# Attention scores of two heads in the two halves of the array's rows, with changes to the routing and to layer 1

**Trace summary.** How to read it: one execution, slowest core, us unless ns; L and a number is a source line. 1 busy time by engine, 2 the same in 40 slices (tenths; PEclk the granted TensorE clock), 3 DMA queues, 4 the chain that set the end, 5 groups by cost and what they waited for, 6 DMA issues and landing times. The chain is left out here.

```text
span 1944.7 us, 42808 instructions
## 1 busy us (share of the span) xinstructions
PE 1594.6 (82%) x12584; PEld 1117.4 (57%) x12585; DVE 1146.1 (59%) x3797; ACT 897.2 (46%) x2117; POOL 579.6 (30%) x830
## 2 busy tenths in 40 slices
PE   0789889977999949998994888888875958888887
PEld 0556656643344437777993566566654736666665
DVE  3677777744556433424442777777761246777774
ACT  0466666642444424334552554555541314455554
POOL 0011111111444336551222234444532013333431
PEclk9999999987999969998997787888886978999999
DMA  6422233319930000001224433333301324434542
GB/s 224 98 67 66 65 73 74 77 29 290 290 111 1 1 1 32 25 32 52 62 62 129 97 89 88 87 86 82 85 14 55 117 68 92 93 82 98 103 84 50
DMA packets 213918, 162.06 MB, mean 83 GB/s; under 512 B 21981, under 2 KB 196927, under 8 KB 213414
## 3 DMA queue, kind: packets, MB, share of 16 engines
q1 hardware_dynamic: 197360, 134.01, 26.9%
q0 software_dynamic: 10496, 19.31, 4.1%
q10 hardware_dynamic: 5942, 7.24, 1.1%
HBM read 69.11 MB, written 92.80 MB: 83 GB/s over the span
## 5 line engine op out<-in xcount | busy, mean ns | idle before, releaser
L472 ACT ACTIVATE prob<-T 128x384 f32<-128x384 f32 (+1 forms) x768 | 364.2, 525 | 129.7 <-PE T L291 95.2
L250 PE MATMUL S<-tri,ident_b 128*128 128x256 bf16 x512 | 152.1, 297 | 100.8 <-DMA stack<-parts_dram 58.4
L574 DVE TENSOR_REDUCE rowmax<-S 128x1 f32<-128x128 f32 x512 | 144.5, 282 | 135.2 <-PE S L269 132.4
L575 DVE TENSOR_REDUCE rowmax<-S 128x1 f32<-128x256 f32 x512 | 211.2, 412 | 0.0
L577 DVE TENSOR_REDUCE rowmax<-S 128x2 f32<-128x512 f32 x256 | 164.5, 684 | 51.9 <-PE S L273 51.9
L313 PE MATMUL O<-prob,vaug 128*32 128x256 f32 (+1 forms) x3072 | 187.6, 364 | 1.4 <-ACT prob L472 1.4
L696 POOL TENSOR_TENSOR X<-X,gated 128x256 f32<-128x256 f32 (+1 forms) x48 | 35.2, 732 | 412.4 <-DVE gated L637 411.2
L250 PE MATMUL T<-tri,ident_b 128*128 128x256 bf16 x512 | 148.8, 291 | 2.7 <-DMA stack<-shift 1.8
L269 PE MATMUL S<-stack 65*128 65x256 bf16 x512 | 150.8, 294 | 0.0
L289 PE MATMUL T<-stack 128*128 128x256 bf16 x512 | 147.9, 289 | 0.0
L460 ACT ACTIVATE oTn<-O 128x256 f32<-128x256 f32 x192 | 73.4, 382 | 147.9 <-PE O L313 147.0
(11 more groups left out here) (404 smaller groups left out, 3964.2 us busy)
## 6 DMA issues: line engine op xcount, KB each, us to landing
stack<-parts_dram SPq DMA_DIRECT2D x192, 192.0 KB, 4.2
parts_dram<-parts SPq DMA_DIRECT2D x96, 192.0 KB, 2.3
sparse_x<-zeros SPq DMA_DIRECT2D x1, 16896.0 KB, 61.8
sparse_y<-zeros SPq DMA_DIRECT2D x1, 16896.0 KB, 121.9
parts_dram<-parts SPq DMA_DIRECT2D x96, 128.0 KB, 1.9
parts_dram<-parts SPq DMA_DIRECT2D x96, 64.0 KB, 1.6
prob<-sparse_x SPq DMA_DIRECT2D x72, 64.0 KB, 1.8
sparse_y<-prob POOLq DMA_DIRECT2D x72, 64.0 KB, 1.8
```

Source lines behind the costliest of these rows:

```text
L250: pe.matmul(bank[:, 0:384].rearrange("p (a c) -> p a c", a=3)[:, 0:3:2, :], m.ident_b[:, :], m.tri2[:, tri, :, :], start=True, stop=False, ...
L472: act.activation(m.prob[:, h % PRING, 0:W], m.T[h % 2][:, 0:W], ACT.Exp, scale=scale)\
L574: dve.tensor_reduce(m.rowmax[:, 0, h:h + 1], S[:, 0:128], AX.X, ALU.max)
L575: r = dve.tensor_reduce(m.rowmax[:, 1, h:h + 1], S[:, 128:384], AX.X, ALU.max)
```

**Starting point.**

| | before |
|---|---|
| median of 3 runs | 1947.42 us (1944.39 to 1958.82) |
| profiled execution | 1947.08 us, span 1944.7 us, mean granted clock 0.916 |
| TensorE busy (PE) | 1594.6 us, 82%, 12584 instructions |
| TensorE weight loads (PEld) | 1117.4 us, 57% |
| VectorE (DVE) | 1146.1 us, 59% |
| ScalarE (ACT) | 897.2 us, 46% |
| GpSimd (POOL) | 579.6 us, 30% |

**Task.**

```python
xn = _layernorm(x, axis=-1)
s = _L0_attn_ref(xn, ...)            # 16 heads of 8 dims, softmax, no mask
g = _silu(_L0_ffn_ref(xn, ...))      # SwiGLU
x = x + s * g
s = _L1_attn_ref(xn, ...)            # recurrence along the tokens
g = _silu(_L1_ffn_ref(xn, ...))      # 8 experts, all computed, two gated per token
s = _L2_attn_ref(xn, ...)            # 16 heads, latent keys, causal
g = _silu(_L2_ffn_ref(xn, ...))      # u + 2 shared experts + best 2 of 8 routed experts
s = _L3_attn_ref(xn, ...)            # 16 heads, rotary, causal
g = _silu(_L3_ffn_ref(xn, ...))      # best 2 of 8 experts with capacity
```

**Change tried.** Heads of a pair take rows 0 to 63 and 64 to 127 of the stacks. The stacks hold eight slots in place of sixteen, and heads are ordered so that one half of a stack is contiguous in DRAM; each half is read by four transfers in place of two. The two heads' matmuls alternate, and a pair waits for both readers of the pair before it. In the routing, the transposes of the normalized tokens (beside those of the rescaled ones) and of the gates are gone; the routed experts' biases are added in the sparse stage by VectorE, and the shared ones by one bf16 product; counting is done in bf16; the statistics are taken one group earlier. In layer 1 two experts' first products of 64 rows stand in the two halves of the array's rows, with their bias moved to the activation, and the decoder's bias is one bf16 product.

```diff
+HALF_ARRAY = 64
+ORDER = [8 * a + 2 * j + r for a in range(2) for r in range(2) for j in range(4)]
+def head_rows(h, count):
+    r = h % 2
+    return slice(HALF_ARRAY * r, HALF_ARRAY * r + count), HEADS // 4 * (h // 8) + h % 8 // 2
...
                         for o in range(2):
-                            sp.dma_start(m.stack[o][u][0:ROWS, hs:hs + HEADS // 2, :].rearrange("p h n -> p (h n)"),
-                                         m.parts_dram[u, o].rearrange("s d x -> (s d) x")[:, width * half:width * (half + 1)])\
-                              .then_inc(stacks_in[half].sem, 16)
+                            for r in range(2):
+                                at, first = HALF_ARRAY * r, width * (2 * half + r)
+                                sp.dma_start(m.stack[o][u][at:at + ROWS, slots, :].rearrange("p h n -> p (h n)"),
+                                             m.parts_dram[u, o].rearrange("s d x -> (s d) x")[:, first:first + width])\
+                                  .then_inc(stacks_in[half].sem, 16)
...
-            def scores(t, b, u, h):
-                if h % 8 == 0:
-                    pe.wait_ge(stacks_in[h // 8].sem, stacks_in[h // 8].at(b, "half"))
-                if h >= 2:
-                    pe.wait_ge(max_dve.sem, max_dve.at(b, f"h{h - 2}"))
...
+            def scores(b, u, pair):
+                if pair % 4 == 0:
+                    pe.wait_ge(stacks_in[pair // 4].sem, stacks_in[pair // 4].at(b, "half"))
+                if pair:
+                    pe.wait_ge(max_dve.sem, max_dve.at(b, f"h{2 * pair - 1}"))
+                elif exists(b - 1):
+                    pe.wait_ge(max_dve.sem, max_dve.at(b - 1, f"h{HEADS - 1}"))
                 if causal:
-                    score_mask(S, 0)
...
+                    for i in range(2):
+                        score_mask(m.S[i], 0)
+                for k in range(TT):
+                    for i in range(2):
+                        at, slot = head_rows(2 * pair + i, ROWS)
+                        rows, cols = m.stack[0][u][at, slot, P * k:P * k + P], m.stack[1][u][at, slot, :]
+                        if causal:
+                            out, cols = (m.S[i][:, 128:384], cols) if k else (m.S[i][:, 0:128], cols[:, 0:128])
+                            mm = pe.matmul(out, rows, cols, start=False, stop=(k == TT - 1), skip_group_check=True)
+                        else:
+                            mm = pe.matmul(m.S[i][:, N * k:N * k + N], rows, cols, start=True, stop=True)
...
+            def scoresT(b, u, pair):
+                if pair:
+                    pe.wait_ge(exp_act.sem, exp_act.at(b, f"h{2 * pair - 1}"))
...
+                        at, slot = head_rows(2 * pair + i, HALF_ARRAY)
...
             def biases(b, u):
-                for k in range(G):
-                    mm = pe.matmul(m.F[u][:, P * k:P * k + P], w.gT[u][:, P * k:P * k + P], w.b2x[:, :],
-                                   start=False, stop=True, skip_group_check=True)
+                pe.matmul(m.F[u][:, :].rearrange("p (k c) -> p k c", k=G), w.ones_b,
+                          w.b2_parts.unsqueeze(1).broadcast_to([P, G, P]),
+                          start=False, stop=True, skip_group_check=True).then_inc(out_pe.sem, 1)
...
-                for k in range(G):
-                    mm = pe.transpose(m.M[0:K, P * k:P * k + P], w.weight[u][:, k, :], m.ident[:, :])
...
-                                mm = pe.transpose(m.M[:, P * k:P * k + P], w.xn[q][:, k, :], m.ident[:, :])
+                                mm = pe.transpose(m.M[:, P * k:P * k + P], w.xr[q][:, k, :], m.ident[:, :])
...
-                                mm = pe.transpose(m.O[:, P * k:P * k + P], w.xr[q][:, k, :], m.ident[:, :])
...
-                    dve.tensor_copy(w.y_out[r], OUT[q][:, 0:P]).then_inc(y_dve.sem, 1)
+                    dve.tensor_tensor(w.y_out[r], OUT[q][:, 0:P],
+                                      w.b2_all[:, bass.ds(e, 1), :].rearrange("p a n -> p (a n)"), ALU.add)\
+                       .then_inc(y_dve.sem, 1)
...
-                pe.matmul(HB[e % 2][:, :], w.We1[:, e, :], w.contT[b % 2], start=True, stop=True).then_inc(in_pe.sem, 1)
+                for i in range(2):
+                    pe.matmul(HB[i][:, :], w.We1[C * i:C * i + C, pair, :], w.contT[b % 2][C * i:C * i + C, :],
+                              start=True, stop=True).then_inc(in_pe.sem, 1)
...
-    act.activation(w.hid[e % 4], HB[e % 2][:, :], ACT.Relu).then_inc(relu_act.sem, 1)
+    act.activation(w.hid[e % 4], HB[e % 2][:, :], ACT.Relu, bias=w.be1[:, e:e + 1]).then_inc(relu_act.sem, 1)
...
-        self.stack = [[sb(f"stack{o}{u}", [P, HEADS, N], BF16) for u in range(2)] for o in range(2)]
+        self.stack = [[sb(f"stack{o}{u}", [P, HEADS // 2, N], BF16) for u in range(2)] for o in range(2)]
```

More of the change, by code:

```diff
@@ L147, in attention_layer @@
         split = turn_new + (2 if rope else 1)
-        stacks_in = [Steps(sem(f"stacks_in{i}"), ["half"], 16 * 2) for i in range(2)]
+        stacks_in = [Steps(sem(f"stacks_in{i}"), ["half"], 16 * 4) for i in range(2)]
         v_act = Steps(sem("v_act"), "v")
@@ L201, in send_shifts @@
                 sp.wait_ge(shift_act.sem, shift_act.at(b, f"half{half}"))
-                hs = HEADS // 2 * half
                 for r in range(2):
-                    sp.dma_start(m.stack[0][u][SHIFT_ROW + r:SHIFT_ROW + r + 1, hs:hs + HEADS // 2, :],
+                    row = HALF_ARRAY * r + ROWS
+                    sp.dma_start(m.stack[0][u][row:row + 2, 4 * half:4 * half + 4, :],
                                  m.shift[half][8 * r:8 * r + 8, :]).then_inc(shift_in[half].sem, 16)
@@ L276, in scoresT @@
[L276 to L286, removed]
-                if causal:
[L288 to L296, removed]
+            def scores(b, u, pair):
[5 more added lines that the diff above has]
+                    pe.wait_ge(max_dve.sem, max_dve.at(b - 1, f"h{HEADS - 1}"))
+                if causal:
+                    for i in range(2):
[9 more added lines that the diff above has]
+                            mm = pe.matmul(m.S[i][:, N * k:N * k + N], rows, cols, start=True, stop=True)
+                        if k == TT - 1:
+                            mm.then_inc(score_pe.sem, 1)
@@ new lines, in scoresT @@
+            def scoresT(b, u, pair):
+                if pair % 4 == 0:
+                    pe.wait_ge(shift_in[pair // 4].sem, shift_in[pair // 4].at(b, "half"))
+                if pair:
+                    pe.wait_ge(exp_act.sem, exp_act.at(b, f"h{2 * pair - 1}"))
+                elif exists(b - 1):
+                    pe.wait_ge(exp_act.sem, exp_act.at(b - 1, f"h{HEADS - 1}"))
+                if causal:
+                    for i in range(2):
+                        score_mask(m.T[i], 1)
+                for k in range(TT):
+                    for i in range(2):
+                        at, slot = head_rows(2 * pair + i, HALF_ARRAY)
+                        rows, cols = m.stack[0][u][at, slot, :], m.stack[1][u][at, slot, P * k:P * k + P]
+                        if causal:
+                            out, rows = (m.T[i][:, 256:384], rows[:, 128:256]) if k else (m.T[i][:, 0:256], rows)
+                            mm = pe.matmul(out, cols, rows, start=False, stop=(k == TT - 1), skip_group_check=True)
+                        else:
+                            mm = pe.matmul(m.T[i][:, N * k:N * k + N], cols, rows, start=True, stop=True)
+                        if k == TT - 1:
+                            mm.then_inc(scoreT_pe.sem, 1)
@@ L339, in body @@
                         if b is not None and 0 <= pair < HEADS // 2:
-                            scores(t, b, u, 2 * pair)
-                            scores(t, b, u, 2 * pair + 1)
+                            scores(b, u, pair)
                     for b, half in ((cur, 1), (nxt, 0)):
@@ L582, in body @@
                                 hs = HEADS // 2 * half
-                                high, both = m.maxparts[:, half, :, 0:8], m.rowmax[:, :, hs:hs + 8]
+                                parts = m.maxparts[:, half, :, :].rearrange("p k (r i j) -> p k r i j", r=2, i=2)
+                                high, low = parts[:, :, :, 0, :], parts[:, :, :, 1, :]
+                                both = m.rowmax[:, :, hs:hs + 8].rearrange("p k (r j) -> p k r j", r=2)
                                 dve.wait_ge(max_dve.sem, max_dve.at(b, f"h{h}"))
@@ L588, in body @@
                                 dve.wait_ge(shift_dve.sem, shift_dve.at(b, f"high{half}"))
-                                dve.tensor_tensor(m.maxparts[:, half, :, 8:16], both, high, ALU.subtract)\
+                                dve.tensor_tensor(low, both, high, ALU.subtract)\
                                    .then_inc(shift_dve.sem, 1)
@@ L719, in route_layer @@
         PAIRS = B * TT // G
-        ln_dve = Steps(sem("ln_dve"), [f"{x}{k}" for x in ("stats", "mean", "xn", "xr") for k in range(G)])
```

(112 more changed lines are left out.)

214 lines of the change are left out of this document (104 added, 110 removed).

**Outcome.** Slower: a run takes 0.99% more time than it did.

The changed kernel takes 1967.6 us (median of 17 runs, 1959.8 to 1974.38); the kernel before took 1946.39 us beside it (17 runs). The ratio is 1.0099 (95% interval 1.0081 to 1.0118): 1% slower. The profiled execution has a span of 1972.0 us against 1944.7 us, and a mean granted clock of 0.881 against 0.916.

The account below looks back on a forecast made before the run. It took attention to be held by TensorE and the ping-pong of two score banks with VectorE and ScalarE. Gains of 28, 21, 19 and 14 us summed to 82 us, so 1865 us, range 1795 to 1925.

Parts of the forecast that it names:

- 28 us of gain in layer 0: Layer 0 attention: half of at most 56 us, which is 4 x 0.11 us in each of 128 slices.
- 21 in the causal layers: Two causal attention layers: a quarter of 84 us, which is 0.33 us in 256 slices.
- 19 in layer 1: Layer 1: two thirds of 29 us, from halving 128 passes of 0.61 us, some 0.16 of it drain.
- 14 in the routing: Routing: 14 of 16 us, by estimate 2 us in eight groups, from eight transposes and four fp32 bias products fewer.
- The two halves of the rows overlap: Attention: products of two heads with at most 64 rows run together, as 16 column-quarter value matmuls do in 1.06 us.
- Half of the paired columns' time is freed: Attention: overlap frees at most 56 us in layer 0, and 84 us from 768 paired columns a head in causal layers.
- The clock of layer 0 was left at its old level: Layer 0: no clock change was forecast; the clock was named only for the last causal layer, at 0.94.
- The wait of a pair for both readers: Attention: a pair waits for both earlier maxima or exponentials, so not all of the gain ends on the path.
- The sentence on how it could end slower: Attention: paired waits stall TensorE 0.25 us in each of 384 slices; 2010 us if halves don't overlap; slower had chance 0.04.
- the longer wait that was forecast: Causal layers: shorter slices only lengthen TensorE's idle time, 100.8 us before a score mask, 58.4 for stacks through DRAM.

**Why the prediction was wrong.**

The prediction was 1865 us, in a range of 1795 to 1925, with a chance of 0.90 for faster; the kernel went from 1946.4 to 1967.6 us. It counted 28 us of gain in layer 0, 21 in the causal layers, 19 in layer 1 and 14 in the routing. The last two came; the two of the attention turned into a loss of some 47 us. Layer 0 lost 34.5 us, and the larger part of them, 18.7, goes back to a clock that fell. A batch below is the attention of one of the 16 sequences in a layer. Point by point:

- **The two halves of the rows overlap: right.** In layer 0 products of two heads start 3 ns apart. (The Trainium skill, "TensorE: Matmul & The Clock Gate", Part 3, gives about 4 ns a tile for packed products; the trace agrees, with 3 ns.)
- **Half of the paired columns' time is freed, at most 56 us in layer 0 and 84 us in the causal layers: this step failed.** It priced the columns and left out the changes of tile size. Going from full-height to half-height products the next start comes after 205 ns, not 109, and going back after 200 ns, not 109; an fp32 product behind the way back has its second pass 0.05 to 0.10 us late besides. Four products of 256 columns save 0.205 us and pay 0.19 for both changes, and up to 0.29 before fp32 products. An estimate from these starts, at full clock: in layer 0 the 16 groups of a batch (scores, and transposed scores, of eight pairs of heads) save 3.3 us, eleven ways in cost 1.1 and eight ways out 1.4 (in four places a score group follows the other at once, and next to products in 32 or 16 columns the kernel before paid as much), so some 0.8 us a batch or 13 us in the layer are freed, instead of 56. In the causal layers the same count, masks and all, gives 0.15 to 0.25 us more a batch, some 6 us in both layers, instead of 84 us gained. The trace before had the price in it: the value products, which use column quarters, began 0.20 us after a score product (228.79 to 228.99 us), where others followed after 0.11. Behind a change the weight load starts with its own product (both at 211.50 us), where it had started with the product before (225.36 us for the one at 225.47). (The Trainium skill, "TensorEngine Tiling (Array Packing)", Key Properties, says that changing the tiling mode drains the engine; it gives no figure. The trace has 0.09 to 0.10 us a change, which agrees; whether the drain or the later weight load is the reason no run separates.)
- **The clock of layer 0 was left at its old level, without a word on it: this step failed, and it is the main cause of the loss there.** It was 1.000 and is 0.905. With less score work between its waits (0.47 us for the row maxima and 1.29 us for the normalization, at 200.7 and 202.4 us), TensorE is put to 1.2 GHz once or twice a batch, and what it does then takes longer: four gate products 1.97 us instead of 1.13. When products of constants were put into two places where it waits, the clock returned to 1.000, a batch of layer 0 went from 25.12 to 23.33 us (22.63 before), and the kernel from a ratio of 1.0099 to 1.0040. So 1.8 of the 2.5 us that a batch of layer 0 lost are the clock's. The waits alone don't bring the clock down: with full-height products and the wait for both readers it stayed at 1.000, with 3.1 us of idle time a batch, and with half-height products and 2.45 us of idle time it was 0.92.
- **The wait of a pair for both readers was seen, and counted as lost gain only.** In the changed kernel TensorE is idle for 4.1 us a batch of layer 0, 2.3 before: more than the 0.8 us that the halves free. Put into the kernel before by itself, the wait costs 0.36 us a batch in layer 0 and leaves the clock there at 1.000, but the whole kernel took 1971.2 us (1950.1 to 1973.6), 25 us more than before and as slow as the whole change; in an execution of 1976.4 us layer 0 ended 11 us later and layer 2 took 12 us longer. Taken out of the changed kernel, it gives back 11 us (1956.3 us); TensorE's idle time in layer 0 falls from 4.1 to 2.45 us a batch, and the batch only from 25.12 to 24.81, since the clock stays at 0.92 and in 53 of 160 groups the two heads' products come apart. So the wait's cost and the clock's don't simply add up. The sentence on how it could end slower named these stalls with halves that don't overlap; what came was halves that do overlap.
- **The causal layers: a quarter of 84 us was counted.** Layer 2 lost 20.4 us, at a clock of 0.82 instead of 0.85; layer 3 gained 7.4 us. In layer 3 TensorE's wait for the stacks from DRAM, 2.06 us a batch, has gone to 0.03, the opposite of the longer wait that was forecast; the smaller reads, which land after 2.3 us and not 4.2, are the likely reason, but no run changed them alone. What layer 2's loss consists of stays open. With the pair's wait alone, in the kernel before, the layer took 329.9 us in one execution and 345.8 in another (333.5 before, 353.9 after the change), at clocks of 0.879 and 0.824; with each head's own wait in the changed kernel it still took 348.7 us, at 0.80.
- **Layer 1 and routing, 19 and 14 us: right in size.** From its first to its last instruction layer 1 took 262.1 us after 277.8 (15.7 less), the routing 146.8 after 166.3 (19.5 less). The sparse stage, which wasn't counted, took 166.9 after 159.6; it has the biases' addition now. With these parts alone the kernel took 1920.4 us, a ratio of 0.985. In layer 1 the half-height products have 512 fp32 columns, 0.43 us a pass at the rate before, so one change of size weighs little: the product behind a pair starts 0.52 us after it.

In sum: the parts beside the attention gave some 26 us (1946.4 to 1920.4), and the attention change cost some 47: 34.5 in layer 0 and 20.4 in layer 2, less 7.4 in layer 3. In layer 0 the lost clock is the larger share: with the clock back at 1.000 the layer ended 18.7 us sooner, of which 10.5 reached the end of the kernel. The finer waits, without the clock, gave the whole kernel 11.3 us.

**What to carry to other kernels.**

Price packing by the start-to-start times at its edges: a group in another tile size has to save more than two changes, here 0.19 us and up to 0.29 before fp32 products, so it pays for long products, for many in a row, or next to products that are in a smaller tile already, not for four short ones between full-height ones. When a change removes TensorE work but its neighbours set the pace, look at which stretches become emptier and what a fall of the granted clock would cost there; a layer at 1.00 has a clock to lose. Products of constants in a wait are a cheap test of that.

**What the runs showed of the hardware that was not expected.**

- Useless matmuls in a wait made layer 0 faster by 1.8 us a batch of 25.12: with them the granted clock stayed at 2.4 GHz.
- The clock fell in the middle of a busy layer: from 200.0 us to the fall at 203.4 us TensorE had worked 1.64 us, and its two waits were 0.47 and 1.29 us.
- Behind a pair of 64-row halves, four fp32 products of full height took 1.13 us at full clock, 1.03 behind full-height products.
- Executions of one kernel, with the pair's wait as the only edit, took 1950 and 1976 us; 16 us of the difference are layer 2's, with its clock at 0.879 or 0.824, while layer 0 was the same to 0.01 us a batch.
